# DLRM tower: the first NOT layer with its rows stationary, begun on half of a gathered row

## The diff under test

- n1 is computed with the rows stationary (128x128) and the weights moving (128x512), like n2. Its result is read by VectorE with the bias added (a new load of 128x1024, broadcast), and is transposed in four fills of four transposes, two during n1 and two during n2, with the relu in the ScalarE and VectorE passes.
- Each of the two first rows is gathered in two halves of 512 columns (first halves first). n1 begins with the first half of the first row; its first units are taken in the order unit 0 and 1 for the first row, then for the second.
- The first two weight units are loaded by ScalarE's queue; the other loads are freed by the first half row.
- 24 warm-up matmuls and 2 more after the first fills, in place of 28. The gathers of the pairs' rows wait for the eighth unit's split in place of the third's; the load and split of the dense inputs, and the load of the late bias, come later.

The diff, cut where buffers, semaphores and signatures are declared:

```diff
@@ -20,7 +20,7 @@
 VOCAB = [1000, 12500, 12500, 1000, 1000, 1000, 1250, 1250]
 NOTS, ANDS, ORS = 2, 2, 1
 SLOTS = NOTS + 2 * ANDS + 2 * ORS
-L_NOT, L_PAIR, L_REST, L_FROM = 0, NOTS, SLOTS, SLOTS + F
+L_NOT, L_PAIR, L_REST, L_FROM = 0, 2 * NOTS, NOTS + SLOTS, NOTS + SLOTS + F
 LISTS = L_FROM + SLOTS
 SKIP = 1 << 20
@@ -28,7 +28,7 @@
 UCOL = 2 * COLS
 RAW, SPLIT = 8, 5
 LAST_PART = 3
-EARLY = {(0, 3): 2, (1, 1): 3}
+EARLY = {(0, 0): 2, (0, 1): 3}
@@ -39,7 +39,7 @@
-TURNED = ("n1", "a1")
+TURNED = ("a1",)
@@ -73,12 +73,16 @@
 BIAS_ROW = {"n2": 0, "z": 2}
 BIASES = 4
-BIAS_AT = 1
+BIAS_AT = 2
 LATE_BIAS = {"o1": 0}
 LATE_W3 = 2 * COLS
 LATE_COLS = LATE_W3 + T2
-LATE_AT = AT["n2", 1] + 6
-WARM_UPS = 28
+LATE_AT = AT["o1", 0] + 2
+DENSE_IN_AT = LATE_AT + 2
+WARM_UPS, MORE_WARM_UPS = 24, 2
+ROWS_FIRST = [(0, (0,)), (1, (0,)), (0, (1,)), (1, (1,)), (2, (0, 1)), (3, (0, 1))]
 BIAS_IN = 6
 BLO = 64
 BSTACK = BLO + BIAS_IN
@@ -103,8 +107,10 @@
 WHOLE_FROM = 2
 FILLS = (
-    [Fill(-1, -1, "row", 0, 0), Fill(-1, -1, "row", 0, FB), Fill(-1, -1, "row", 1, 0, blocks=2)]
-    + [Fill(0, 0, "row", 1, 2, blocks=2), Fill(0, 2, "row", 1, FB)]
+    [Fill(-1, -1, "row", 0, 0, blocks=2), Fill(-1, -1, "row", 0, 2, blocks=2)]
+    + [Fill(0, 0, "row", 1, 0), Fill(0, 1, "row", 0, FB), Fill(1, 1, "row", 1, FB)]
+    + [from_stage("relu", AT["n1", 1] + 2, 1, X_HID[0], 0, "n1", 0), from_stage("relu", AT["n1", 1] + 3, 0, X_HID[1], 0, "n1", 1)]
+    + [from_stage("relu", AT["n2", 0], 0, X_HID[0], 1, "n1", 0), from_stage("relu", AT["n2", 0], 1, X_HID[1], 1, "n1", 1)]
     + [Fill(AT["n2", 1] + u, p, "field", s, 0) for s, (u, p) in zip(FIRST + SECOND, ((1, 0), (1, 1), (2, 0), (2, 1)))]
     + [Fill(AT["a1", 0] + u, p, "field", s, FB) for s, (u, p) in zip(FIRST + SECOND, ((1, 3), (2, 1), (3, 1), (3, 3)))]
     + [Fill(AT["a1", 0] + u, 1, "field", s, k) for u, s, k in ((4, 6, 0), (5, 7, 0), (6, 6, FB), (7, 7, FB))]
@@ -124,9 +130,9 @@
 PLACE_AT = {AT["n2", c + 1] - 1 if c == 0 else AT["a1", 0] - 1: c for c in range(2)}
 NOTS_LEFT_AT = AT["a1", 1] + 1
 PAIRS_AT = {AT["a1", 1] + 1: 0, AT["z", 0] - 1: 1}
-DENSE_AT = AT["n1", 1] + 1
+DENSE_AT = AT["a1", 0] + 6
 COUNT_AT = AT["n1", 1] + 2
-PAIRS_FROM = 2
+PAIRS_FROM = 7
 UNPAIRED_AT = AT["n1", 1]
 SOURCES_AT = AT["n1", 1] + 3
 UNPAIRED_FROM = AT["n2", 0] + 4
@@ -134,8 +140,7 @@
 def splits_after(unit):
-    n1_end = AT["n2", 0] - 1
-    first = {0: [], 1: list(range(4, SPLIT + 2)), n1_end - 1: [], n1_end: [n1_end + SPLIT - 1, n1_end + SPLIT]}
+    first = {0: [], 1: [4, 5], 2: [], 3: [6, 7], 4: [8, 9]}
     return first.get(unit, [unit + SPLIT] if unit + SPLIT < UNITS else [])
@@ -160,7 +165,7 @@
 def read_by_act(stage):
-    return STAGES[stage][0] in TURNED + ("n2", "t1")
+    return STAGES[stage][0] in ("n2", "a1", "t1")
 def read_count(stage, result):
@@ -170,14 +175,12 @@
 def turned_for(name, slot, k):
-    if name == "n2":
-        return k // 2 + 1
     if name == "z" and slot == X_AND:
-        return KC // 2 + k // FB + 1
+        return k // FB + 1
     return None
-def tower(nc, tables, units, bias_rows, late_bias, dense, numbers, ident_in, y_dram):
+def tower(nc, tables, units, bias_rows, first_bias, late_bias, dense, numbers, ident_in, y_dram):
     f32, f32r, i32 = mybir.dt.float32, mybir.dt.float32r, mybir.dt.int32
     ALU, ACT, AX = mybir.AluOpType, mybir.ActivationFunctionType, mybir.AxisListType
     ctx = ExitStack()
...
@@ -280,19 +280,23 @@
                 sp.dma_start(wraw[:, u % RAW, :], units[u, :, :]).then_inc(raw_in[u % RAW], 16)
             sp.dma_start(num_sb[:, :], numbers).then_inc(lists_in, 16)
-            load(0)
             sp.dma_start(ident[:, :], ident_in).then_inc(ident_in_sem, 16)
-            load(1)
-            sp.wait_ge(row_in[0], 16)
+            sp.wait_ge(half_in[0][0], 16)
             for u in range(2, RAW):
                 load(u)
-                if u == 3:
+                if u == 4:
+                    sp.dma_start(late[:, 0:H], first_bias.to_broadcast([P, H])).then_inc(first_bias_in, 16)
+                if u == 5:
                     sp.dma_start(bias_raw, bias_rows).then_inc(bias_in, 16)
-            sp.dma_start(dense_raw, dense).then_inc(dense_in, 16)
             for u in range(RAW, UNITS):
                 if u == LATE_AT:
+                    sp.wait_ge(dve_read, 2 * NOTS)
                     sp.dma_start(late[:, :], late_bias.to_broadcast([P, LATE_COLS])).then_inc(late_in, 16)
+                if u == DENSE_IN_AT:
+                    sp.dma_start(dense_raw, dense).then_inc(dense_in, 16)
                 sp.wait_ge(w_split, u - RAW + 1)
                 load(u)
@@ -312,16 +316,19 @@
             pool.memset(rem[:, :], 0.0).then_inc(cleared, 1)
-            pool.wait_ge(lists_ready, 1)
-            for s in range(NOTS):
-                gather(rows[:, s, :], tables, L_NOT + s, row_in[s])
-            pool.wait_ge(lists_ready, 2)
+            half_rows = tables.rearrange("r (h c) -> (r h) c", h=2)
+            for c in range(2):
+                pool.wait_ge(lists_ready, c + 1)
+                for s in range(NOTS):
+                    gather(rows[:, s, c * COLS:(c + 1) * COLS], half_rows, L_NOT + c * NOTS + s, half_in[c][s])
+            pool.wait_ge(lists_ready, 3)
             pool.wait_ge(w_hi, PAIRS_FROM + 1)
             for s in range(NOTS, SLOTS):
                 gather(rows[:, s, :], tables, L_PAIR + s - NOTS, row_in[s])
-            pool.wait_ge(lists_ready, 3)
+            pool.wait_ge(lists_ready, 4)
             pool.wait_ge(w_hi, UNPAIRED_FROM + 1)
             pool.wait_ge(cleared, 1)
@@ -341,7 +348,7 @@
                 src = rows[:, f.slot, f.k0 * P:(f.k0 + f.blocks) * P]
                 if f.kind == "row":
-                    pe.wait_ge(row_in[f.slot], 16)
+                    pe.wait_ge(half_in[f.k0 // FB][f.slot], 16)
                 elif f.kind == "field":
                     pe.wait_ge(placed, PLACED.index(n) + 1)
@@ -376,16 +383,12 @@
                             n = filled_by(slot, k, u, part)
                             if t == 0 and n is not None:
-                                pe.wait_ge(fill_hi if u == 0 and d == 0 else fill_lo, n + 1)
+                                pe.wait_ge(fill_lo, n + 1)
                         out = bank(i, t // 2)[:, t % 2 * 2 * P:(t % 2 + 1) * 2 * P]
                         w = wsp[:, u % SPLIT, :, d * COLS + t * P:d * COLS + (t + 1) * P]
                         first = j == 0 and d == 0 and t % 2 == 0
                         last = j == len(STAGES[i][2]) - 1 and d == unit.chunks - 1 and t % 2 == 1
-                        if u == 0 and d == 0:
-                            pe.matmul(out, w[:, 0, :], x[:, :, 0, :], start=first, stop=False)
-                            pe.matmul(out, w[:, 1, :], x[:, :, 0, :], start=False, stop=False)
-                            continue
                         pe.matmul(out, w[:, 0, :], x[:, :, 0, :], start=first, stop=False)
                         pe.matmul(out, w[:, 0, :], x[:, :, 1, :], start=False, stop=False)
                         mm = pe.matmul(out, w[:, 1, :], x[:, :, 0, :], start=False, stop=last)
@@ -394,17 +397,20 @@
                         if t % 2:
                             for n, f in fills_at(u, part):
                                 fill(n, f)
-                    if u == 0 and d == 0:
-                        first_low_products(i, x)
-            def first_low_products(i, x):
-                pe.wait_ge(fill_lo, 1 + max(filled_by(slot, 0, 0, 0) for slot in range(NOTS)))
-                for t in range(FB):
-                    for n, f in fills_at(0, t // 2) if t % 2 else ():
-                        fill(n, f)
-                    out = bank(i, t // 2)[:, t % 2 * 2 * P:(t % 2 + 1) * 2 * P]
-                    pe.matmul(out, wsp[:, 0, 0, t * P:(t + 1) * P], x[:, :, 1, :], start=False, stop=False)
+            def open_sum(ps, unit):
+                slot = unit.slots[0]
+                pe.wait_ge(fill_hi, 1)
+                for d in range(unit.chunks):
+                    for part in range(2):
+                        pe.matmul(ps, X[:, slot, unit.k0 + d, 0, :], wsp[:, 0, part, d * COLS:(d + 1) * COLS],
+                                  start=d == 0 and part == 0, stop=False)
+                pe.wait_ge(fill_lo, 1)
+                for d in range(unit.chunks):
+                    pe.matmul(ps, X[:, slot, unit.k0 + d, 1, :], wsp[:, 0, 0, d * COLS:(d + 1) * COLS],
+                              start=False, stop=False)
             pe.wait_ge(warm_ready, 1)
             warm_up(fill_ps[3], WARM_UPS)
@@ -412,6 +418,7 @@
             pe.wait_ge(ident_in_sem, 16)
             for n, f in fills_at(-1):
                 fill(n, f)
+            warm_up(fill_ps[3], MORE_WARM_UPS)
             for i, (name, c, stage_units) in enumerate(STAGES):
                 if i >= 2:
                     wait_read(pe, i - 2, SUMS[i - 2] - 1)
...
@@ -441,8 +449,14 @@
                     if name in TURNED:
```

(67 more changed lines are left out.)

## The computation

```python
e = jnp.stack([tbl_f[ids[:, f]] for f in range(8)], axis=1)       # (1024, 8, 1024)
x_not = jnp.take(e, not_idx, axis=1)                              # 2 fields
t = jnp.tanh(relu(x_not @ Wn1 + bn1) @ Wn2 + bn2)                 # 1024x1024 each
iv = e.at[:, not_idx, :].set(t)

def pair_fuse(pairs, W1, b1, W2, b2):                             # W1: 2048x1024
    v = jnp.concatenate([iv[:, pairs[:, 0]], iv[:, pairs[:, 1]]], axis=-1)
    return relu(v @ W1 + b1) @ W2 + b2

sum_res = and_out.sum(1) + or_out.sum(1) + einsum('bfh,f->bh', iv, remaining)
z = sum_res / count
h = relu(concat([z, dense_ctx], 1) @ W_top1 + b_top1)
y = relu(h @ W_top2 + b_top2) @ W_top3
```

## Baseline

| what | value |
|---|---|
| time, 3 runs | 173.07, 190.66, 192.28 us |
| the profiled execution's own time | 171.62 us |
| its span, slowest core (all cores 168.5 to 169.8) | 169.8 us |
| granted TensorE clock, mean of a core | 0.998 to 1.000 |
| PE busy | 162.5 us (96%) |
| DVE busy | 118.1 us (70%) |
| ACT busy | 99.3 us (58%) |
| DMA | 41.81 MB, mean 246 GB/s |
| share of the chain that ended last | PE 90%, DMA 5%, issue 1%, DVE 1%, POOL 1% |

### Its profile

The page is one execution under the profiler, slowest core; times in us unless marked ns, Lnnn a source line. Parts: engine busy times, 40 slices in busy tenths (PEclk is TensorE's granted clock), DMA queues, the critical chain, the costliest instruction groups (busy, mean ns, idle before and its releaser), DMA issues.

```text
span 169.8 us, 2702 instructions; the slowest of 8 cores (168.5 to 169.8 us)
## 1 busy us (share of the span) xinstructions
PE 162.5 (96%) x1043; PEld 147.5 (87%) x1043; DVE 118.1 (70%) x155; ACT 99.3 (58%) x123; POOL 27.8 (16%) x21
## 2 busy tenths in 40 slices
PE   6967999999999999999999999999999999999983
PEld 5747999998888889999998888899999988888982
DVE  3661796884488857846664999687965289999721
ACT  3341977539565564556549878566342498778430
POOL 2500384000401404640530050000000000000000
PEclk9999999999999999999999999999999999999999
DMA  5889999999999985644639999999997547996000
GB/s 116 254 228 320 312 321 342 322 313 332 326 247 335 328 283 151 201 168 129 225 127 183 331 262 277 319 329 359 338 376 271 183 172 241 302 297 231 0 0 0
DMA packets 12867, 41.81 MB, mean 246 GB/s; under 512 B 2591, under 2 KB 2719, under 8 KB 12854
## 3 DMA queue, kind: packets, MB, share of 16 engines
q1 hardware_dynamic: 10550, 37.44, 66.5%
q0 software_dynamic: 2304, 4.20, 10.5%
HBM read 45.82 MB, written 0.00 MB: 270 GB/s over the span
## 4 chain that ended last, share of the span: by engine, by line
PE 90%; DMA 5%; issue 1%; DVE 1%; POOL 1%; ACT 0%; POOLq 0%; DVEq 0%
PE acc_ps L471 14%; PE acc_ps L473 14%; PE acc_ps L472 14%; PE acc_ps L391 13%; PE acc_ps L390 13%; PE acc_ps L389 13%; PE fill_ps L353 5%; DMA rows<-tables,lists 4%; DMA num_sb<-numbers 1%; PE acc_ps L359 1%; POOL rows L308 1%; PE acc_ps L465 1%; PE acc_ps L386 0%; PE acc_ps L387 0%; PE acc_ps L407 0%
## 5 line engine op out<-in xcount | busy, mean ns | idle before, releaser
L675 DVE TENSOR_TENSOR wsp<-wraw,wsp 128x1024 fp32r<-128x1024 f32 x69 | 83.0, 1223 | 28.1 <-ACT wsp L489 24.8
L489 ACT ACTIVATE wsp<-wraw 128x1024 fp32r<-128x1024 f32 x69 | 72.3, 1061 | 37.2 <-PE acc_ps L391 16.7
L389 PE MATMUL acc_ps<-X,wsp 128*128 128x256 f32 x188 | 54.0, 287 | 0.0
L391 PE MATMUL acc_ps<-X,wsp 128*128 128x256 f32 x188 | 53.2, 283 | 0.0
L390 PE MATMUL acc_ps<-X,wsp 128*128 128x256 f32 x188 | 53.2, 283 | 0.0
L471 PE MATMUL acc_ps<-wsp,X 128*128 128x512 f32 (+1 forms) x114 | 43.4, 380 | 0.0
L473 PE MATMUL acc_ps<-wsp,X 128*128 128x512 f32 (+1 forms) x114 | 42.6, 373 | 0.0
L472 PE MATMUL acc_ps<-wsp,X 128*128 128x512 f32 (+1 forms) x114 | 42.5, 373 | 0.0
L389 PEld LDWEIGHTS acc_ps<-X,wsp 128*128 128x128 f32 x188 | 36.0, 192 | 0.1
L390 PEld LDWEIGHTS acc_ps<-X,wsp 128*128 128x128 f32 x188 | 36.0, 192 | 0.1
L391 PEld LDWEIGHTS acc_ps<-X,wsp 128*128 128x128 f32 x188 | 36.0, 191 | 0.0
(11 more groups left out here) (76 smaller groups left out, 62.9 us busy)
## 6 DMA issues: line engine op xcount, KB each, us to landing
wraw<-units SPq DMA_DIRECT2D x69, 512.0 KB, 8.4
late<-late_bias SPq DMA_DIRECT2D x1, 640.0 KB, 16.9
pair<-dense SPq DMA_DIRECT2D x1, 324.0 KB
staged<-bias_rows SPq DMA_DIRECT2D x1, 141.1 KB
rows<-tables,lists POOLq DMA_INDIRECT x8, 11.1
rem<-tables,lists POOLq DMA_INDIRECT x8, 7.4
ident<-ident_in SPq DMA_DIRECT2D x1, 72.0 KB, 4.7
num_sb<-numbers SPq DMA_DIRECT2D x1, 48.0 KB, 2.3
```

Source lines behind the costliest of these rows:

```text
L389: pe.matmul(out, w[:, 0, :], x[:, :, 0, :], start=first, stop=False)
L391: mm = pe.matmul(out, w[:, 1, :], x[:, :, 0, :], start=False, stop=last)
L489: act.activation(wsp[:, u % SPLIT, 0, :], wraw[:, u % RAW, :], ACT.Copy).then_inc(w_hi, 1)
L675: dve.tensor_tensor(wsp[:, u % SPLIT, 1, :], wraw[:, u % RAW, :], wsp[:, u % SPLIT, 0, :].bitcast(f32), ALU.subtract).then_inc(w_split, 1)
```

## Measured

Change in run time: +3.2%.

| | kernel before | changed kernel |
|---|---|---|
| times, us | 171.46, 173.07 | 176.62, 177.58, 178.18 |
| ratio of the changed kernel to the one before | | 1.032 (95% interval 1.026 to 1.037) |
| span of the slowest core in the profiled execution | 169.8 | 174.5 |

The change makes the kernel 3.2% slower, where 1.2% faster was forecast. The times of 190 us and more, of either kernel, are of executions in which part of the chip was slowed, and are left out.

What follows compares the result with a forecast made beforehand. TensorE was taken to bound the kernel from its first product on, the second row gather before that. Terms -3.8 + 1.5 + 0.3 = -2.0 us, from 173.07 us, gave 171.0 us, between 168.6 and 173.2.

Steps and rivals of the forecast that it cites:

- -3.8 us at the start: Opening: first products need only half of one row, so the first product comes near 10.3 us, 3.8 us earlier.
- +1.5 us of work: TensorE in n1 and n2: products, fills and four added result transposes sum to 25.2 us against 23.7, giving back 1.5 us.
- the first gather is issued as before: Opening: first gather issued at 4.86 us as before, half the bytes there by about 8.5 us.
- That end of the warm-ups: Opening: the 24 warm-ups bound the start after the half row lands, and end about 9.4 us.
- the forecast first product: After the warm-ups, two short fills, a ScalarE pass and two more warm-ups give a first product near 10.3 us.
- the closely spaced opening: Opening: each product waits closely on a fill's ScalarE and VectorE pass; 0.3 us added.
- The way named as the strongest to the slower side: Freed loads delay half gathers and units 2 and 3, TensorE idles and slows: near 176.5 us; over 2% slower given 0.09.
- n1 gives back 0.6 us: n1 with rows stationary: 96 products, 22.1 us, and five fills of four transposes, 2.2 us, against 23.7 us before.
- two fills in n2 0.9 us: n2: two further fills of transposes of n1's result fall into it, costing TensorE 0.9 us.
- the later gathers, the dense load and the late bias don't matter: After the opening: these loads move in time that TensorE doesn't wait for; no cost given.
- the rest shifts as a whole: Rest of the kernel: should shift as a whole, profiled span going from 169.8 to about 167.8 us.

## Afterwards

### Why the prediction was wrong

The main cause of the slowdown is the move of the first two weight loads to ScalarE's queue. With that part alone undone, the changed kernel's ratio to the kernel before is 1.011 instead of 1.032; that part alone, made in the kernel before, gives 1.027. It is not the only cause: n1 with the rows stationary takes TensorE 3.0 us longer (with its share in n2), and the early start is followed by waits.

The forecast was -3.8 us at the start, +1.5 us of work and +0.3 us of waits, -2.0 us in all. Measured on the mean core were -1.8, +3.0 and +2.9 us, +4.1 us in all; the work is read on one core that hardly waited, and what n1 and n2 took beyond it is put down to waits and clock. Step by step:

- The prediction said that the first gather is issued as before. This step failed. Before, SyncE issued the numbers from which the row lists are made at 0.75 us and the first weight unit behind them at 1.20 us, and VectorE read the numbers at 2.9 us (mean of the cores). With ScalarE issuing two units of 512 KB at 0.74 us, the 48 KB of the numbers shared the DMA engines with them and were read at 3.8 to 5.9 us, 4.8 us on the mean core. All rows hang on those numbers, so the first gather went out at 6.6 us, not 4.7 us. With the two loads back on SyncE's queue it went out at 4.6 us. By the Trainium skill, "DMA: Bandwidth & Descriptors", section "Queues, rings and completion order", each DMA engine takes turns between the queues that have work for it, a packet at a time, and SyncE's and ScalarE's queues run on the same 16 engines. By that rule, the trace agrees: the numbers slowed only where the weights were on the other queue beside them, and not where they were behind them on the same one.
- This step alone does not turn the sign: with the queue undone the kernel is still 1.1% slower. Of the 2.0 us by which the gather was late, only 0.8 us reached the first product (11.5 against 10.7 us), as the warm-ups run to 9.4 us either way. That end of the warm-ups was forecast rightly, and the forecast first product, near 10.3 us, is 0.4 us from the 10.7 us. The remaining 0.7 us of the start are in what it was compared with: 14.06 us is the first product of the slowest core before, and the mean of the eight is 13.3 us.
- It gave 0.3 us to the closely spaced opening. This term was mis-sized by far. Two weight units and the first half rows give TensorE 24 products of 0.23 us, 5.5 us; after an early start they are used up near 17 us, and unit 2 and the second half rows are not ready. In the changed kernel TensorE waited 1.6 to 4.1 us for rows, and with the queue undone 0.9 to 2.5 us for the fill that stands behind unit 2's split, on every core. With the further loads freed by the last half gather instead of the first, unit 2 was split from 16 to 20 us and the time grew (190.86 against 187.53 us, on one chip); with units 2 and 3 loaded at once the rows were held up, and the first product came at 14.9 us instead of 10.7 us. Between 10 and 20 us there is little room in the DMA engines: their busy share was 0.85 to 0.96 with the queue undone.
- The way named as the strongest to the slower side (loads and half gathers on the same engines, TensorE idle, then at a lower pace), with 176.5 us, is part of what happened, and near the measured 176.6 to 178.2 us. It was given too small a chance, and the queue's part was not in it, so that the number came near is partly luck. In the changed kernel the granted clock of two of the eight cores fell to 0.50 for 2 us, once from 12 and once from 20 us on; in the kernel before with only ScalarE's queue, whose waits are longer, seven cores had stretches of 4 us at 0.50 to 0.59, where 0.50 is 1.2 GHz. By the Trainium skill, "TensorE: Matmul & The Clock Gate", section "What's actually happening", the throttled clock is the default state and activity releases it. By that rule, the trace agrees: in that kernel the 0.50 stood behind stretches in which TensorE was mostly idle, on its slowest core busy 1.65 and 0.79 us of two times 4 us.
- It said that n1 gives back 0.6 us and two fills in n2 0.9 us, for the products and transposes that n1 now needs. The mechanism was right and the size low. On a core with hardly a wait (queue undone, granted clock 1.00 from 8 to 36 us, 0.2 us waited for rows or splits) n1 took 25.4 us, against the 23.7 us of before and the 24.3 us of the forecast, and the first half of n2 12.7 us against 11.4 us. Together 3.0 us, where 1.5 us had been forecast. That alone uses up the 2.7 us which the earlier start brings with the queue undone.
- It said that the later gathers, the dense load and the late bias don't matter, and that the rest shifts as a whole. This held. Behind the first half of n2 the slowest cores took 120.6 us in both kernels (174.5 - 53.9 and 169.8 - 49.2).
- The new load of n1's bias was no cause: without it, and without the bias, the time was 187.14 us against 187.53 us on the same chip.

So the 3.2 points are the queue and an early start that costs more than it brings. By the ratios the queue is 2.1 points and the rest 1.1. The changed kernel and the one with the queue undone were not timed beside each other, though, and by their times as they stand (177.5 and 175.4 us on average) the queue is 1.2 points. The rest was seen on both chips on which the queue was undone, with a ratio of 1.011 to the kernel before on each. How it splits between TensorE's added work and the waits stays open: no order of the loads was found that leaves both rows and weights on time, and n1 as before on a half row was not tried.

### What to carry to other kernels

Look after a tiny load at the head of a dependent chain (indices, lists): see in the timeline not only what stands before it on its queue but what every other queue issues in the same microsecond. Here, issuing 1 MB of weights 0.45 us earlier on a second queue made the first gather 2 us later. And before a start is moved forward, count how long the data that will be there can feed TensorE, and when the next piece lands; if that is later, the start only moves the wait, and TensorE may pay again with its clock. Compare a start on the same core or as a mean of all: the first product of before came between 12.6 and 14.1 us on the eight cores.

### What was not expected of the hardware

- The same small load took until 3.8 to 5.9 us to be read on the eight cores of one execution when 1 MB was issued beside it on another queue, and until 2.5 to 3.2 us when the weights were behind it.
- 256 KB gathered took longer than 512 KB: the last half gather stands in the chain with 9.39 us, the whole row before with 6.74 us. More loads were out beside the half gather; no run separates their share.
- A stretch of 4 us with 1.54 us of TensorE work was followed by 4 us at 0.58 of the clock, and 12 matmuls where 20 went at the full one.
